# Four transformer layers on eight cores: the first unit of each three-pass layer in plain float32, and a third slot for raw weights

## The diff under test

- In unit 0 of `fa`, `f1` and `f2` the products are plain float32, with the raw weights and the unsplit source; ScalarE writes the hidden rows straight to a ring of their own (`whole`). `weights_first` and `first_source` are gone: `fa`'s weights are split by ScalarE and GpSimd during unit 0, in pieces, and the source for unit 1 by VectorE at steps 4 and 5 of unit 0.
- The first expert's raw weights are in use until unit 0 is done, and there is a third raw slot from region b on. The gates and the ring use room of the cross-attention.
- In the self-attention TensorE gets extra matmuls (`hold_clock`) in the last five jobs before the first step and in the first two steps.

```diff
+def slot_of(net):
+    return net % 2 if net < 3 else (net - 2) % 3
...
+    split = [e for e in range(n_exp) if e >= 1 or NCH > 1]
...
+                if e == 0:
+                    sp.wait_ge(y_step, NF)
...
+                m.send_for(sp, next_in_slot(first + e))
...
             for k in range(KD):
+                if u == 0:
+                    mm = pe.matmul(m.ps[:, f % RING, 0:CW], raw1(0)[:, k, at_f], src[:, k, at(c)], start=k == 0, stop=k == KD - 1)
+                else:
+                    mm = three(...)
...
+                if u == 0:
+                    mm = pe.matmul(to, raw2(0)[:, f, at_o], whole[:, f % RING, :], start=f == 0, stop=f == NF - 1)
...
+                if u == 0:
+                    if f >= RING:
+                        act.wait_ge(y_step, f - RING + 1)
+                    act.activation(whole[:, f % RING, :], full, func, bias=bias).then_inc(h_raw, 1)
...
+                if u == 0:
+                    high_of(split[0], f)
+                elif c == NCH - 1 and e + 1 < n_exp:
+                    high_of(e + 1, f)
...
+                if f in (4, 5) and (u == 0 or c + 1 < NCH) and u + 1 < len(units) and (NCH > 1 or u == 0):
+                    (high_source if f == 4 else low_source)(dve, c + 1)
...
-    def weights_first(pool):
-        m.landed(pool, first)
-        for high, low, raw, high_done, done in ((w1h, w1l, raw1, w1_high, w1_split), (w2h, w2l, raw2, w2_high, w2_split)):
-            pool.tensor_scalar(high[:, 0], raw(0), 1.0, 1.0, ALU.mult, ALU.mult).then_inc(high_done, PIECES)
-            pool.wait_ge(high_done, PIECES)
-            pool.tensor_tensor(low[:, 0], raw(0), high[:, 0].bitcast(F32), ALU.subtract).then_inc(done, PIECES)
...
             if n % 2 == 1 and n // 2 < NKC:
                 values_of(n // 2)
+            elif n >= 2 * NKC:
+                pe.wait_ge(vector_set, 3)
+                hold_clock(pe, m, 2, 4, TB)
...
+            if step < 2:
+                hold_clock(pe, m, 3, 4, TB)
...
-            r.run([n6, biases, xb, f1.weights_first, n7, f1.sources, f1, exponentials_table(), prefetch("c")])
+            r.run([third, n6, biases, xb, n7, f1, exponentials_table(), prefetch("c")])
```

More of the change, by code:

```diff
@@ L68, with next_in_slot @@
 NETS = [("fa", 0)] + [("f0", e) for e in range(EB)] + [("f1", e) for e in range(E)] + [("f2", e) for e in range(E)] + [("f3", 0)]
+def slot_of(net):
+    return net % 2 if net < 3 else (net - 2) % 3
+def next_in_slot(net):
+    return net + 2 if net < 2 else net + 3
 class Part:
@@ L155, in chunk_of, with hold_clock @@
     return TB if width == TA else P
-def hold_clock(pe, m, count, bank):
+def hold_clock(pe, m, count, bank, column=0):
     for _ in range(count):
-        pe.matmul(m.ps[:, bank, 0:P], m.mean_w[:, :], m.ones[:, 0:P], start=True, stop=True)
+        pe.matmul(m.ps[:, bank, column:column + P], m.mean_w[:, :], m.ones[:, 0:P], start=True, stop=True)
 def layer_norm(r, m, name, src, dst, width, src_ready, gain=None, shift=None, linear_of=None, plus=None, plus_ready=always, plus_gain=None,
@@ L452, in cross_attention @@
     sc = sb("sc", [P, 2, hv, S2])
-    pr = sb("pr", [P, LAG + 1, hv, S2])
-    prT = sb("prT", [S2, 2, hv, P])
+    room = sb("room", [P, 2048])
+    pr = room[:, 0:(LAG + 1) * hv * S2].rearrange("p (n h s) -> p n h s", n=LAG + 1, h=hv)
+    room_T = sb("room_T", [P, 2 * hv * P])
+    prT = room_T[0:S2, :].rearrange("s (n h q) -> s n h q", n=2, h=hv)
     mx = sb("mx", [P, 2, hv])
@@ L671, in cross_attention @@
     part.keys_of_context = keys_of_context
+    part.room = room, room_T
     return part
@@ L702, in biases_by_offset, with experts @@
     return part
-def experts(r, m, name, src, src_ready, dst, n_exp, width, func, b1, b2, gates=None, routing=None, logits_first=False, banks_free=None):
+def experts(r, m, name, src, src_ready, dst, n_exp, width, func, b1, b2, gates=None, routing=None, logits_first=False, banks_free=None, room=None):
     CW = TB
@@ L720, in experts @@
     first = NETS.index((name, 0))
-    slots = min(n_exp, 2)
     (w1_high, w2_high, w1_split, w2_split, src_high, src_split, h_full, h_raw, h_high,
@@ L728, in sb @@
         return r.buffer(f"{name}_{nm}", shape, dt)
-    xh, xl = sb("xh", [P, KD, width], F32R), sb("xl", [P, KD, width], F32R)
+    split = [e for e in range(n_exp) if e >= 1 or NCH > 1]
+    slots = min(len(split), 2)
+    kept = min(NCH, 2)
+    xh, xl = sb("xh", [P, kept, KD, CW], F32R), sb("xl", [P, kept, KD, CW], F32R)
     w1h, w1l = sb("w1h", [P, slots, KD, FF], F32R), sb("w1l", [P, slots, KD, FF], F32R)
     w2h, w2l = sb("w2h", [P, slots, NF, D], F32R), sb("w2l", [P, slots, NF, D], F32R)
+    whole = room[1][:, 0:RING * CW].rearrange("p (r q) -> p r q", r=RING)
     hh, hl = sb("hh", [P, RING, CW], F32R), sb("hl", [P, RING, CW], F32R)
     if gates is not None:
-        gate = sb("gate", [P, n_exp, width])
+        gate = room[0][:, :].rearrange("p (e q) -> p e q", e=n_exp)
     units = [(e, c) for e in range(n_exp) for c in range(NCH)]
@@ L741, in raw1 @@
     def raw1(e):
-        return m.raw1[:, (first + e) % 2]
+        return m.raw(first + e)[0]
     def raw2(e):
-        return m.raw2[:, (first + e) % 2]
+        return m.raw(first + e)[1]
     def piece1(w, q):
@@ L753, in piece2, with nth @@
         return w[:, q * (NF // PIECES):(q + 1) * (NF // PIECES), :]
+    def nth(e):
+        return split.index(e)
     def sync(sp):
@@ L761, in sync @@
                 sp.dma_start(gate[:, :, :], gates.unsqueeze(0).broadcast_to([P, n_exp, width])).then_inc(gate_in, 16)
[L762 to L767, removed]
+            if next_in_slot(first + e) < len(NETS):
+                if e == 0:
+                    sp.wait_ge(y_step, NF)
+                if e in split:
+                    sp.wait_ge(w1_high, PIECES * (nth(e) + 1))
+                    sp.wait_ge(w1_split, PIECES * (nth(e) + 1))
+                    sp.wait_ge(w2_high, PIECES * (nth(e) + 1))
+                    sp.wait_ge(w2_split, PIECES * (nth(e) + 1))
+                m.send_for(sp, next_in_slot(first + e))
     def tensor(pe):
@@ L776, in hidden_of @@
             e, c = units[u]
-            J, s = u * NF + f, e % slots
+            J = u * NF + f
+            at_f = slice(f * P, (f + 1) * P)
+            if u == 0 and f == 0:
+                src_ready(pe, CW)
+                m.landed(pe, first)
             if u == 0 and f == 1 and banks_free:
                 banks_free(pe)
[L780 to L783, removed]
+            if u >= 1 and f == 0:
+                pe.wait_ge(src_split, max(c, 1))
+                pe.wait_ge(w1_split, PIECES * (nth(e) + 1))
             if J >= RING:
-                pe.wait_ge(h_split, J - RING + 1)
+                pe.wait_ge(h_raw, min(J - RING + 1, NF))
+            if J - RING >= NF:
+                pe.wait_ge(h_split, J - RING + 1 - NF)
             for k in range(KD):
-                at_f = slice(f * P, (f + 1) * P)
-                mm = three(m.ps[:, f % RING, 0:CW], w1h[:, s, k, at_f], w1l[:, s, k, at_f], xh[:, k, at(c)], xl[:, k, at(c)],
-                           k == 0, k == KD - 1)
+                if u == 0:
+                    mm = pe.matmul(m.ps[:, f % RING, 0:CW], raw1(0)[:, k, at_f], src[:, k, at(c)], start=k == 0, stop=k == KD - 1)
+                else:
+                    s = nth(e) % slots
+                    mm = three(m.ps[:, f % RING, 0:CW], w1h[:, s, k, at_f], w1l[:, s, k, at_f], xh[:, c % kept, k, :], xl[:, c % kept, k, :],
+                               k == 0, k == KD - 1)
             mm.then_inc(h_full, 1)
@@ L793, in out_of @@
             e, c = units[u]
-            s = e % slots
-            pe.wait_ge(h_split, u * NF + f + 1)
+            if u == 0:
+                pe.wait_ge(h_raw, f + 1)
+            else:
+                pe.wait_ge(h_split, (u - 1) * NF + f + 1)
             if f == 0:
-                pe.wait_ge(w2_split, PIECES * (e + 1))
+                if u >= 1:
+                    pe.wait_ge(w2_split, PIECES * (nth(e) + 1))
                 if u >= 2:
@@ L803, in out_of @@
                 at_o = slice(o * P, (o + 1) * P)
-                mm = three(m.ps[:, 4 + 2 * (u % 2) + o, 0:CW], w2h[:, s, f, at_o], w2l[:, s, f, at_o],
-                           hh[:, f % RING, :], hl[:, f % RING, :], f == 0, f == NF - 1)
+                to = m.ps[:, 4 + 2 * (u % 2) + o, 0:CW]
+                if u == 0:
+                    mm = pe.matmul(to, raw2(0)[:, f, at_o], whole[:, f % RING, :], start=f == 0, stop=f == NF - 1)
+                else:
+                    s = nth(e) % slots
+                    mm = three(to, w2h[:, s, f, at_o], w2l[:, s, f, at_o], hh[:, f % RING, :], hl[:, f % RING, :], f == 0, f == NF - 1)
             mm.then_inc(y_step, 1)
@@ L822, in tensor, with free_for, high_of @@
             hold_clock(pe, m, 6, 0)
-    def steps_taken(e):
-        return e * NCH * NF
+    def free_for(e):
+        return (e - slots + 1) * NCH * NF
     def scalar(act):
-        def high_of_next(e, f):
```

(107 more changed lines are left out.)

## The program it belongs to

```python
# layer 0, after its attentions: a plain feed-forward, 256 -> 1024 -> 256
ff = jax.nn.relu(x @ lin1_w.T + lin1_b) @ lin2_w.T + lin2_b
# then a self-attention with 32 heads of 8 features over 1024 tokens
p = jax.nn.softmax(jnp.einsum('bqhd,bkhd->bhqk', q, k) / np.float32(np.sqrt(hd)), axis=-1)
...
# layer 1: all 8 experts, the best 4 of each token mixed
topk_weights, topk_indices = jax.lax.top_k(routing_weights, K)
h = jax.nn.gelu(jnp.einsum('bsd,edh->bseh', x, up_w))
expert_outputs = jnp.einsum('bseh,ehd->bsed', h, down_w)
...
# layer 2: all 8 experts, the best 2 of each token mixed
h = jax.nn.silu(jnp.einsum('nd,edh->enh', xt, we1) + be1[:, None, :])
eo = jnp.einsum('enh,ehd->end', h, we2) + be2[:, None, :]
```

## Baseline

| | before |
|---|---|
| time, median of 3 runs | 684.05 us (683.19 to 685.95) |
| the profiled execution | 684.11 us |
| its span on the slowest core | 682.3 us |
| spans of the 8 cores | 676.9 to 682.3 us |
| TensorE busy | 600.5 us (88%), 4684 matmul instructions |
| VectorE busy | 460.2 us (67%) |
| ScalarE busy | 331.9 us (49%) |
| GpSimd busy | 233.4 us (34%) |

### Profiler output for the unedited kernel

The page is one execution under the profiler, slowest core; times in us unless marked ns, Lnnn a source line. Parts: engine busy times, 40 slices in busy tenths (PEclk is TensorE's granted clock), DMA queues, the critical chain, the costliest instruction groups (busy, mean ns, idle before and its releaser), DMA issues. The chain is left out here.

```text
span 682.3 us, 12127 instructions; the slowest of 8 cores (676.9 to 682.3 us)
## 1 busy us (share of the span) xinstructions
PE 600.5 (88%) x4684; PEld 479.7 (70%) x4684; DVE 460.2 (67%) x892; ACT 331.9 (49%) x646; POOL 233.4 (34%) x199
## 2 busy tenths in 40 slices
PE   6958987997799999998948799999598899998985
PEld 4636767994454444447736799999478899997774
DVE  3395657777668799950485866767856776766557
ACT  3235533334623577785305556663136666653351
POOL 3280050005510000000350569892803689850011
PEclk9879997998897699998969799999799899999997
DMA  8913000000057200000753066464230266530000
GB/s 246 276 53 125 2 0 1 1 1 1 1 160 270 104 1 2 1 2 1 238 145 124 1 194 217 147 233 138 78 124 2 82 229 210 163 124 1 1 1 15
DMA packets 43823, 63.39 MB, mean 93 GB/s; under 512 B 7699, under 2 KB 36214, under 8 KB 43446
## 3 DMA queue, kind: packets, MB, share of 16 engines
q1 hardware_dynamic: 43766, 62.62, 28.3%
HBM read 58.87 MB, written 5.05 MB: 94 GB/s over the span
## 5 line engine op out<-in xcount | busy, mean ns | idle before, releaser
L865 POOL TENSOR_TENSOR f_w1l<-raw,f_w1h 128x512 fp32r<-128x512 f32 x56 | 70.8, 1295 | 77.8 <-ACT f_w1h L837 77.7
L909 DVE CAST f_hh<-ps 128x256 fp32r<-128x256 f32 x128 | 53.9, 421 | 49.8 <-ACT ps L853 48.9
L1561 DVE TENSOR_REDUCE self_mp<-ps 128x1 f32<-128x512 f32 x128 | 81.1, 684 | 8.9 <-PE ps L1374 6.6
L771 PE MATMUL ps<-f_hh,f_w2h 128*128 128x256 f32 x256 | 74.5, 291 | 8.2 <-DVE f_hl L911 8.2
L1512 ACT ACTIVATE self_pr<-ps 128x1024 f32<-128x1024 f32 x64 | 65.3, 1024 | 30.5 <-PE ps L1461 30.5
L853 ACT ACTIVATE ps<-ps,vec_sb 128x256 f32<-128x256 f32 x96 | 43.0, 448 | 66.5 <-PE ps L773 66.4
L871 POOL TENSOR_TENSOR f_w2l<-raw,f_w2h 128x512 fp32r<-128x512 f32 x56 | 71.0, 1296 | 9.5 <-ACT f_w2h L841 9.5
L771 PE MATMUL ps<-f_xh,f_w1h 128*128 128x256 f32 x256 | 73.6, 287 | 0.1
L772 PE MATMUL ps<-f_xl,f_w1h 128*128 128x256 f32 x256 | 73.3, 286 | 0.0
L773 PE MATMUL ps<-f_xh,f_w1l 128*128 128x256 f32 x256 | 73.3, 286 | 0.0
L772 PE MATMUL ps<-f_hl,f_w2h 128*128 128x256 f32 x256 | 73.3, 286 | 0.0
(11 more groups left out here) (341 smaller groups left out, 1402.9 us busy)
## 6 DMA issues: line engine op xcount, KB each, us to landing
raw<-in_f_w SPq DMA_DIRECT2D x38, 1024.0 KB, 8.2
raw<-in_fa_w SPq DMA_DIRECT2D x2, 1024.0 KB, 10.5
self_kk<-self_keys SPq DMA_DIRECT2D x1, 2048.0 KB, 10.7
f_gate<-gates SPq DMA_DIRECT2D x2, 1024.0 KB, 7.2
bias_table<-bias_by_offset SPq DMA_DIRECT2D x2, 616.0 KB, 7.1
x_all<-in_xT SPq DMA_DIRECT2D x2, 512.0 KB, 6.4
square_a_sb<-in_square_a SPq DMA_DIRECT2D x1, 1024.0 KB, 10.5
square_slots<-in_square_s SPq DMA_DIRECT2D x1, 1024.0 KB, 15.1
```

The source lines that it names most:

```text
L771: pe.matmul(out, st_h, mv_h, start=first, stop=False)
L865: pool.tensor_tensor(piece1(w1l[:, e % slots], q), piece1(raw1(e), q), piece1(w1h[:, e % slots], q).bitcast(F32), ALU.subtract).then_inc(w ...
L909: dve.tensor_copy(hh[:, f % RING, :], hidden).then_inc(h_high, 1)
L1561: dve.tensor_reduce(mp[:, g % 2, i, j, half:half + 1], source, AX, ALU.max).then_inc(misc_free, 1)
```

## On the chip

New time over old: 0.967, so faster.

The changed kernel is faster: the ratio to the kernel before is 0.967, 95% interval 0.962 to 0.973. Its undisturbed executions took 661.13 and 662.62 us, against 684.05 us. In some executions of the kernels of this study a few cores were granted a lower clock than the others; the comparisons leave these out where nothing else is said, while the median over four executions of the changed kernel, 670.41 us, includes two of them (678.2 and 680.86 us; a fifth took 688.65 us).

The account below looks back on a forecast made before the run. TensorE was taken to bound the three-pass layers, but to wait at their seams for VectorE, held up by GpSimd's splits. Gains and losses of 25 - 8.5 + 16 + 3.5 = 36 us gave 648 us, range 638 to 660.

Parts of the forecast that it names:

- Main cause: Ahead of fa, f1 and f2: without GpSimd's whole-matrix splits VectorE's operations no longer stretch; 9, 9 and 7 us gained.
- The forecast's 9 us for the second layer: Ahead of f1: TensorE's 9.27 us idle time before the scores goes with GpSimd's splits; 9 us gained.
- The plain unit's price: First units of fa, f1, f2: 32 plain products cost 14.3 instead of 11.4 us; three units lose 8.5 us.
- The way to a slower kernel: Plain units stay at half clock after an idle stretch, 30 us each: 695 us in all; slower by over 0.5% 0.02.
- The 2 us ahead of fa: First three-pass layer: TensorE no longer waits for the source split; 2 us gained.
- The self-attention: Its 20 us at granted clock 0.50 would last some 15 us at full clock; 3.5 us of the 5 counted.
- 7 us gained in each routed layer: f1 and f2: TensorE waits neither for the source split nor for the hidden split behind VectorE's routing; 7 us each.
- nothing for the third slot: Third raw-weight slot: it only pays for weights that stay in use longer; counted as no time.
- 1.2 us per layer: Ahead of the three-pass layers: TensorE's wait for the source split goes, about 1.2 us per layer.

## Looking back

### Why the prediction was right or wrong

The time was forecast at 648 us (638 to 660); the changed kernel takes about 662 us. The direction, the main cause and most terms were right; one step was wrong, and it is worth nearly 18 us. That the forecast was missed by only 14 us is in part luck: with that step repaired the kernel took 643 to 644 us, some 4 us less than forecast, as other terms came out better than they were counted, the first unit of fa among them.

**Main cause, right.** The kernel became faster because GpSimd no longer splits whole weight matrices ahead of the three layers whose products are made of three float32r passes (fa, f1 and f2). While they ran, the splits held up VectorE; their removal was forecast to give 25 us. The stages ahead of fa, f1 and f2 shrank by 10.8, 6.3 and 8.5 us (medians of eight cores), 25.6 in all. With the splits put back and their result unused, the kernel took 693 us instead of 662, and VectorE's 128x256 operation again took 4.58 us, ending with GpSimd's 4.81 us operation, instead of 0.41 us. The forecast's 9 us for the second layer came from one core; there the stage did shrink by 10.2 us, on five others by some 6, as the splits meet other VectorE operations. The Trainium skill states the cause in "SBUF — State Buffer", section "Who interferes with whom": a VectorE instruction with two SBUF inputs contends with a GpSimd instruction that reads SBUF, one in a two-port mode contends with GpSimd, and the port pair that the two share is an exclusive lock. The trace agrees for two SBUF inputs: a subtraction between SBUF tensors took 3.48 us beside a GpSimd split and 0.80 us after the splits' end.

**The plain unit's price, right, but in one layer cancelled by luck.** The first unit of each of the three layers takes plain float32 products, forecast at 0.45 us each against 0.36 us for three passes, 2.8 us a unit. 28 products run in the 12.2 us before f1's second unit begins: 0.44 us each. The way to a slower kernel, plain units at half clock, did not happen: the granted clock was 1.00 through the first units of fa, f1 and f2. In fa the unit's extra cost was met by a gain that the forecast had not counted: fa's first 5.9 us ran at a granted clock of 0.50 before the change and at 1.00 after it, so that fa took 49.1 us before and 48.9 after. The 2 us ahead of fa, where the source split was, came as forecast (6.3 to 4.4 us).

**The self-attention, right.** Holding the clock there with added matmuls was forecast to give 3.5 us. They lengthened the stretch before the first step from 14.9 to 17.4 us and shortened the steps from 96.7 to 89.9 us, 4.3 us net; without them the granted clock was 0.50 at the first step again and the steps took 96.8 us.

**The step that failed: 7 us gained in each routed layer, and nothing for the third slot.** The forecast counted 7 us in each of f1 and f2 for waits that plain products do not have, and nothing for the third slot of raw weights. After the plain unit's 2.8 us that left some 4 us a layer; instead f1 and f2 became 4.0 and 8.0 us longer. The stall that was counted, 3.3 us behind VectorE's routing in the first unit, did vanish. But the first expert's raw weights are now in use until the first unit ends, so SyncE waits for that end and then sends 2 MB, and the gates' store and fetch stand behind both in SyncE's order. I had taken the slots for space alone and not read what else waits in that queue. The fetch went out 8.45 us after the 8 KB store instead of 1.4, VectorE waited 6.5 to 9.8 us on every core for the gates in the second unit, TensorE stalled 5.2 to 8.5 us in f1 and 6.6 to 8.2 in f2, and slow passes followed (6.1 us at a granted clock of 0.55 in f1). With the gates issued ahead of the weights and nothing else changed, f1 and f2 took 96.5 and 97.6 us and the kernel 643 to 644 us: 18 us less, and a net gain in these layers of 4.2 and 1.6 us. So the term that was wrong is the nothing for the third slot; the 7 us hold for f1, while in f2 some 4.4 us came, and why not more stays open. The Trainium skill says in "DMA: Bandwidth & Descriptors", section "Queues, rings and completion order", that each DMA engine takes a queue's descriptors in ring order. The trace agrees: the 8 KB store let the fetch go after 1.4 us with nothing ahead of it, and after 8.45 us behind 2 MB.

**A smaller error in the same step.** 1.2 us per layer was counted for the source split. Only 0.8 us came back ahead of f1 (9.0 to 8.2 us) and nothing ahead of f2 (8.7 to 8.8 us): before the change TensorE had the router's or the linear layer's products to do meanwhile.

### What to carry to other kernels

An engine off the critical path can stretch another one's short operations by its own long ones: before moving such work, look for operations that end exactly when the other engine's do. When a buffer is held longer, the wait for it moves in the issuing engine's order, and everything behind it moves too; read that order, and put a small transfer that a result waits for ahead of bulk prefetches. A stage whose TensorE is busy all through at half clock may be bound by another engine at full clock, and a few matmuls at its beginning can pay for themselves: here 2.5 us of them gave back 6.8.

### What the runs showed of the hardware

Which VectorE operations GpSimd holds up depends on their operands. In the kernel with GpSimd's splits put back ahead of the layers, on VectorE around GpSimd's operation from 345.12 to 350.09 us:

```profile
345.12 4.97 POOL L929 TENSOR_TENSOR f_w2l<-raw,f_w2h 128x2048 fp32r<-128x2048 f32 x1
...
345.62 0.79 DVE L656 TENSOR_TENSOR xb_sc<-ps,xb_cap 128x616 f32<-128x616 f32 x1
346.44 0.80 DVE L659 TENSOR_REDUCE xb_mx<-xb_sc 128x8 f32<-128x616 f32 x1
347.27 3.48 DVE L661 TENSOR_TENSOR xb_sc<-xb_sc,xb_mx 128x616 f32<-128x616 f32 x1
...
352.32 0.80 DVE L661 TENSOR_TENSOR xb_sc<-xb_sc,xb_mx 128x616 f32<-128x616 f32 x1
```

The minimum with one operand from PSUM and the reduction keep their 0.8 us; the subtraction with both operands in SBUF lasts to 350.75 us, 0.66 us past GpSimd's end, and takes 0.80 us when GpSimd is done. An operation on one SBUF tile and a column of constants was held up too: 4.58 us in the first region of this kernel, 0.41 us without the splits. So the same splits cost less where they fall among reductions and operations that read PSUM. In the kernel before, on the profiled core, whose xb shrank by 10.2 us, the splits met the operations that prepare the mask, one of which took 4.57 us; on a core whose xb shrank by some 6 us the same operation came before the splits and took 0.23 us.
